# A decoder layer on one core: preparation in chunks, q loaded ahead of the Wo write, and a passage between the two stages with its own banks

## The diff under test

At the start the q weight and the first block of x are loaded in four pieces each, with a semaphore for each piece; ScalarE and VectorE split weight and x piece by piece, and the first two projection steps of block 0 run interleaved, piece by piece. Wo gets places of its own in the region of the attention tiles, so that the k and q loads of block 0 are issued ahead of the Wo write; the first write to `p1` waits for the Wo write. In the passage the out-projection of block 0 uses four banks and its splitting on ScalarE and VectorE moves into the last softmax; the scan goes ahead of the first norm; the turns, squares and sums of the last block's attention, and its scaling on GpSimd, move into the first feed-forward block; the w1 load is waited for in halves, and the loads of the passage change their order.

```diff
@@ -155,10 +155,12 @@
         w_b = sb("c", "w_b", [P, 2 * D], BF16)
         restart()
-        wo_hi = sb("c", "wo_hi", [P, KC, D], F32R)
+        w_raw = sb("c", "w_raw", [P, 3, KC, D], F32)
+        spot["c"] += G * H * 4
         wo_lo = sb("c", "wo_lo", [P, KC, D], F32R)
         spot["c"] -= KC * D * 4
-        w_raw = sb("c", "w_raw", [P, 4, KC, D], F32)
+        wo_raw = sb("c", "wo_raw", [P, KC, D], F32)
+        wo_hi = sb("c", "wo_hi", [P, KC, D], F32R)
         restart()
         woh = sb("x", "woh", [P, KC, D], F32R)
...
@@ -260,6 +265,9 @@
         def weight_part(m, k, w, part):
             return w[:, m, k, :] if m < 3 else (wo_hi, wo_lo)[part][:, k, :]
+        def weight_raw(m):
+            return w_raw[:, m, :, :] if m < 3 else wo_raw[:]
+
         def rsqrt(step, y, x, t1, t2):
             step(nc.vector.tensor_scalar(y.bitcast(I32), x.bitcast(I32), -0.5, RSQRT_MAGIC, ALU.mult, ALU.add))
...
@@ -292,14 +300,14 @@
             return slice(r * D, (r + 1) * D)
         def proj_bank(i, t):
-            return ps_o[:] if later(i) else ps_f[:, t % 2, :]
+            return ps_o[:] if later(i) else (ps_f[:, 0, :], ps_f[:, 1, :], ps_t[:], ps_o[:])[t]
         def scan_bank(i, t):
-            return ps_o[:] if t % 2 and later(i) else ps_t[:]
+            return ps_o[:] if t % 2 else ps_t[:]
         def x2_bank(i, t):
-            return ps_t[:] if t % 2 == 0 else ps_o[:] if later(i) else ps_f[:, 1, :]
+            return ps_o[:] if t % 2 else ps_t[:]
         def phase_a(eng, body):
...
@@ -373,7 +381,7 @@
             def first_half_load(i):
-                hold(*([(s_ps, at(i, 16, 0))] if later(i) else [(zeroed, 2), (wo_wr, 32)]),
+                hold(*([(s_ps, at(i, 16, 0))] if later(i) else [(zeroed, 2)]),
                      *f_written(i, (0, 1, 5, 6, 7)))
                 k2_load(i)
                 q_load(i, 0)
...
@@ -412,10 +420,11 @@
                 sp.dma_start((w1_scr, w2_scr)[u][i], w_in[:]).then_inc(wt_wr, 16)
             def qkvo_load(m):
-                sp.dma_start(w_raw[:, 3 - m, :, :], w_qkvo[m]).then_inc(wraw_ld[m], 16)
-
-            qkvo_load(0)
-            sp.dma_start(x_raw[:, 0, :, :], xt_in[0]).then_inc(xa_ld, 16)
+                sp.dma_start(weight_raw(m), w_qkvo[m]).then_inc(wraw_ld[m], 16)
+
+            for k in range(KC):
+                sp.dma_start(w_raw[:, 0, k, :], w_qkvo[0, :, k, :]).then_inc((*wq_part, wraw_ld[0])[k], 16)
+                sp.dma_start(x_raw[:, 0, k, :], xt_in[0, :, k, :]).then_inc((*x_part, xa_ld)[k], 16)
             qkvo_load(1)
             w_load(0, 0)
             qkvo_load(2)
...
@@ -442,9 +451,9 @@
                     v2_load(i - 1)
                 w_write(i, 0)
                 w_load(i, 1)
+                first_half_load(i)
                 if not later(i):
                     wo_write()
-                first_half_load(i)
                 if do_2:
                     o_write(i - 2)
...
@@ -474,17 +483,22 @@
             sp.dma_start(xb[:], x_t[0]).then_inc(xb_ld, 16)
             v2_load(NSB - 1)
             hold((s_ps, at(NSB, 16, 0)))
-            for part in (slice(0, NSB // 2), slice(NSB // 2, NSB)):
+
+            def w1_load(n):
+                part = slice(n * NSB // 2, (n + 1) * NSB // 2)
                 sp.dma_start(w1[:, part, :, :].rearrange("p i k n -> p i (k n)").bitcast(F32),
-                             w1_scr[part].rearrange("i p n -> p i n")).then_inc(w1_ld, 16)
+                             w1_scr[part].rearrange("i p n -> p i n")).then_inc(w1_ld[n], 16)
+
+            w1_load(0)
+            hold((ot_hi, 1), (ot_lo, 1), (cx_sq, TT))
+            load_first(1)
+            dbd_load(NSB - 1)
+            w1_load(1)
             o_write(NSB - 2)
-            dbd_load(NSB - 1)
             hold((av_ps, at(NSB, 16, 0)))
             for n, part in enumerate((slice(0, NSB // 2), slice(NSB // 2, NSB))):
                 sp.dma_start(w2[:, n * HC // 2:(n + 1) * HC // 2, :].rearrange("p (i r) d -> p i (r d)", r=2).bitcast(F32),
                              w2_scr[part].rearrange("i p n -> p i n")).then_inc(w2_ld[n], 16)
-            hold((ot_hi, 1), (ot_lo, 1), (op_ps, TT), (cx_sq, TT))
-            load_first(1)
             hold((x2_done, TT))
             sp.dma_start(xb[:], x_t[1]).then_inc(xb_ld, 16)
             o_write(NSB - 1)
...
@@ -527,8 +541,6 @@
                 for k in range(KC):
                     if n % 4 == 0 and not later(i):
                         pe.wait_ge(wtr_lo, n + k + 1)
-                    if n == 0 and not later(i):
-                        pe.wait_ge(xt_lo, k + 1)
                     for w, xx in ((wh, xth), (wh, xtl), (wl, xth)):
                         last = nc.tensor.matmul(ps_f[:, n % 2, :], w[:, n // 4, k, cols], xx[:, par, k, :],
                                                 start=(k == 0 and xx is xth and w is wh),
...
@@ -587,9 +599,25 @@
                     pe.wait_ge(const_ok, 5)
                 nc.tensor.matmul(sums_bank(u, r), blk[:], w_b[:, half(r)], start=True, stop=True).then_inc(wt_ps, 1)
+            def project_first():
+
+                for k in range(KC):
+                    pe.wait_ge(wtr_lo, k + 1)
+                    pe.wait_ge(xt_lo, k + 1)
+                    for n in range(2):
+                        for w, xx in ((wh, xth), (wh, xtl), (wl, xth)):
+                            last = nc.tensor.matmul(ps_f[:, n, :], w[:, 0, k, n * P:(n + 1) * P], xx[:, 0, k, :],
+                                                    start=(k == 0 and xx is xth and w is wh),
+                                                    stop=(k == KC - 1 and w is wl))
+                        if k == KC - 1:
+                            last.then_inc(f_ps, 1)
+
             def body(i, par, do_2, do_1):
                 for n in range(12):
-                    project(i, n, par)
+                    if later(i) or n >= 2:
+                        project(i, n, par)
+                    elif n == 0:
+                        project_first()
                     if do_2 and n in AT_MIX:
                         mix(i - 2, AT_MIX.index(n), 0, G // 4)
                     if do_1 and n in AT_SCORES:
...
@@ -613,8 +641,10 @@
                         pe.wait_ge(f_ev, at(NSB, 12, 0))
                 elif later(i):
                     pe.wait_ge(y_done, at(i, TT, t))
-                elif t >= 2:
-                    pe.wait_ge(y_done, t - 1)
+                elif t == 2:
+                    pe.wait_ge(wt_gs, 4 * NSB)
+                elif t == 3:
+                    pe.wait_ge(av_cp, 4 * (NSB - 1))
                 rows = slice(t * P, (t + 1) * P)
                 for k in range(KC):
                     for a, w in ((oth, woh), (oth, wol), (otl, woh)):
...
@@ -631,8 +661,8 @@
                 if t == 0:
                     pe.wait_ge(cx_sq, at(i, TT, TT))
                     pe.wait_ge(scanned, at(i, 8, 8))
-                elif not later(i):
-                    pe.wait_ge(z_done, t)
+                    if not later(i):
+                        pe.wait_ge(y_done, TT)
                 elif t == 1:
                     pe.wait_ge(y_done, at(i, TT, TT))
                 else:
...
@@ -657,10 +687,9 @@
             def up(i, j):
+                if not later(i) and j % (HC // 2) == 0:
+                    pe.wait_ge(w1_ld[j // (HC // 2)], 16)
                 if j == 0:
-                    if not later(i):
-                        pe.wait_ge(w1_ld, 32)
-                        pe.wait_ge(y_done, TT)
                     pe.wait_ge(xx_hi, at(i, TT, TT))
                     pe.wait_ge(xx_lo, at(i, TT, TT))
                 if j >= 2 or later(i):
...
@@ -761,19 +790,22 @@
         @block.scalar
         def _(act):
             def w_upper(m, k):
-                if k == 0:
+                if m == 0:
+                    act.wait_ge((*wq_part, wraw_ld[0])[k], 16)
+                elif k == 0:
                     act.wait_ge(wraw_ld[m], 16)
-                nc.scalar.activation(weight_part(m, k, wh, 0), w_raw[:, 3 - m, k, :], ACT.Copy,
+                nc.scalar.activation(weight_part(m, k, wh, 0), weight_raw(m)[:, k, :], ACT.Copy,
                                      scale=QSCALE if m == 0 else 1.0).then_inc(wtr_hi, 1)
             def x_upper(i, par, k):
-                if k == 0:
+                if not later(i):
+                    act.wait_ge((*x_part, xa_ld)[k], 16)
+                elif k == 0:
                     act.wait_ge(xa_ld, at(i, 16, 16))
                 nc.scalar.activation(xth[:, par, k, :], x_raw[:, par, k, :], ACT.Copy).then_inc(xt_hi, 1)
             for k in range(KC):
                 w_upper(0, k)
-            for k in range(KC):
                 x_upper(0, 0, k)
             for k in range(KC):
                 w_upper(1, k)
...
@@ -896,20 +928,16 @@
             exps(NSB - 1, 1)
             mixed(NSB - 2, 0)
             mixed(NSB - 2, 1)
-            exps(NSB - 1, 2)
             for k in range(KC):
                 ctx_square(0, k)
```

(52 more changed lines are left out.)

## The program it belongs to

```python
x = layernorm(x + attention(x))   # q, k, v = x@Wq.T, x@Wk.T, x@Wv.T; for every token a softmax over
                                  # 32 x 32 scores between its own heads; diff = att1 - lam*att2; diff @ v;
                                  # divided by its root mean square; @ Wo.T + bo
x = layernorm(x + xattn(x, ctx))  # r = decay*r + ctx*ctx along the sequence (a scan); x * r
x = layernorm(x + ffn(x))         # h = relu(x @ w1.T)**2; h / rms(h) @ w2.T; w1 and w2 are ternary by
                                  # groups of 64, with their scales
```

## Baseline

| | before |
|---|---|
| measured, median of 3 runs | 1162.05 us (1158.12 to 1164.16) |
| profiled execution, its own time | 1160.84 us |
| span of that execution in the trace | 1159.0 us |
| TensorE matmuls, busy | 1042.1 us (90%) |
| VectorE, busy | 926.5 us (80%) |
| ScalarE, busy | 565.7 us (49%) |
| GpSimd, busy | 243.5 us (21%) |
| mean granted TensorE clock, of full speed | 0.956 |

### One profiled run, no edit

How to read it: one execution, slowest core, us unless ns; L and a number is a source line. 1 busy time by engine, 2 the same in 40 slices (tenths; PEclk the granted TensorE clock), 3 DMA queues, 4 the chain that set the end, 5 groups by cost and what they waited for, 6 DMA issues and landing times.

```text
span 1159.0 us, 20344 instructions
## 1 busy us (share of the span) xinstructions
PE 1042.1 (90%) x6992; PEld 825.5 (71%) x7008; DVE 926.5 (80%) x1668; ACT 565.7 (49%) x866; POOL 243.5 (21%) x237
## 2 busy tenths in 40 slices
PE   6799999899998998443799999999999999999994
PEld 5577676676776776333688888888888888888883
DVE  4368888888888999968678797997979969789555
ACT  5323333343433342310656666575665675656672
POOL 5211252525252525050602002020020010200000
PEclk9899999999999999666799999999999999999997
DMA  7967696859596868786321311412114113100010
GB/s 279 279 159 174 141 239 142 238 140 241 140 244 143 205 148 203 199 239 227 122 42 37 74 37 36 109 36 67 42 36 109 36 34 74 37 34 4 1 37 36
DMA packets 165671, 139.71 MB, mean 121 GB/s; under 512 B 139872, under 2 KB 139872, under 8 KB 159456
## 3 DMA queue, kind: packets, MB, share of 16 engines
q1 hardware_dynamic: 94432, 113.57, 35.8%
q10 hardware_dynamic: 71168, 25.17, 8.6%
HBM read 82.09 MB, written 52.43 MB: 116 GB/s over the span
## 4 chain that ended last, share of the span: by engine, by line
PE 64%; DVE 20%; ACT 5%; issue 4%; DMA 3%; SPq 2%; POOL 1%; ACTq 1%; DVEq 0%; POOLq 0%
PE ps_f L670 20%; PE ps_s L686 19%; PE ps_f L533 9%; PE ps_o L621 7%; PE ps_s L550 5%; DVE row_sum L1012 2%; DVE sc L995 1%; DVE row_max L998 1%; DVE st L989 1%; SPq L389 1%; DVE o_sb L1045 1%; PE ps_f L621 1%; DVE st L1023 1%; DVE sc L993 1%; DVE xtl L961 1%
## 5 line engine op out<-in xcount | busy, mean ns | idle before, releaser
L670 PE MATMUL ps_f<-x2h,w 128*128 128x512 f32 x512 | 204.8, 400 | 1.6 <-DVE x2l L1193 1.6
L670 PE MATMUL ps_f<-x2l,w 128*128 128x512 f32 x512 | 201.4, 393 | 0.0
L686 PE MATMUL ps_s<-w,hh 128*128 128x512 f32 x500 | 196.6, 393 | 0.0
L686 PE MATMUL ps_s<-w,hl 128*128 128x512 f32 x500 | 194.9, 390 | 0.0
L533 PE MATMUL ps_f<-xth,wh 128*128 128x512 f32 x384 | 159.4, 415 | 12.9 <-DVE xtl L961 9.6
L1201 DVE TENSOR_TENSOR hl<-h_sb,hh 128x512 fp32r<-128x512 f32 x128 | 95.5, 746 | 94.5 <-ACT hh L885 94.4
L533 PE MATMUL ps_f<-xtl,wh 128*128 128x512 f32 x384 | 150.6, 392 | 0.0
L533 PE MATMUL ps_f<-xth,wl 128*128 128x512 f32 x384 | 150.6, 392 | 0.0
L550 PE MATMUL ps_s<-qbd,k 128*32 128x128 f32 x2048 | 125.1, 411 | 17.7 <-DMA qbd<-q_scr 17.4
L1391 POOL TENSOR_TENSOR xb<-xb,bob 128x512 f32<-128x512 f32 x32 | 47.4, 1512 | 430.5 <-DMA xb<-in_x 430.5
L550 PEld LDWEIGHTS ps_s<-qbd,k 128*32 128x32 f32 x2048 | 83.4, 147 | 54.1 <-DMA qbd<-q_scr 15.4
(11 more groups left out here) (134 smaller groups left out, 1807.1 us busy)
## 6 DMA issues: line engine op xcount, KB each, us to landing
x_raw<-in_x_turned SPq DMA_DIRECT2D x8, 1024.0 KB, 7.5
q_scr<-f_sb ACTq DMA_DIRECT2D x32, 256.0 KB, 3.8
k_scr<-f_sb ACTq DMA_DIRECT2D x32, 256.0 KB, 2.6
w_scr<-w_in SPq DMA_DIRECT2D x16, 512.0 KB, 5.2
v_scr<-f_sb ACTq DMA_DIRECT2D x32, 256.0 KB, 5.6
k<-k_scr SPq DMA_DIRECT2D x8, 1024.0 KB, 8.0
qbd<-q_scr SPq DMA_DIRECT2D x128, 64.0 KB, 4.2
v<-v_scr SPq DMA_DIRECT2D x64, 128.0 KB, 5.6
```

The lines of the kernel that those rows point to most:

```text
L670: last = nc.tensor.matmul(ps_f[:, j % 2, :], w1[:, j // 2, k, (j % 2) * P:(j % 2 + 1) * P], xx[:, k, :], start=(k == 0 and xx is x2h), sto ...
L686: last = nc.tensor.matmul(ps_s[:, t, :], a[:, j % 4, t * P:(t + 1) * P], w2[:, j, :], start=(j == 0 and a is hh), stop=(j == HC - 1 and a ...
```

## On the chip

Change in run time: -1.1%.

The kernel after the change takes 1149.21 us (median of 4 runs, 1146.96 to 1153.26); beside it the kernel before took 1163.11 us. The ratio is 0.9888, 95% interval 0.9842 to 0.9934: about 14 us less, 8 to 18 by the interval. The forecast was 1137 us, with a range up to 1149.

A forecast was written before the change was run, and what follows sets the result against it. TensorE was taken to bound the loops, and the chain it waits on to count where the change touches; 10 + 16 + 4 - 3 - 4 = 23 us, and a little for a higher clock, gave 1137 us, range 1125 to 1149.

The forecast's parts named there:

- the start's gain: Start: the scores of block 0 come about 10 us earlier, by quartered loads and a shorter wait for q.
- the first block's loss: First feed-forward block: 4 us gained from GpSimd's bias, about 3 given back for turns and 4 for a queued load.
- a higher clock: Whole kernel: a little more than the summed 23 us, some 2 us, from TensorE's granted clock.
- the gain from loading in pieces: Start: with q weight and x in quarters, the first matmul comes near 6, about 3.5 us earlier.
- the price of the turns in the first block: First feed-forward block: four turns, squares and sums now share it with ScalarE and VectorE, costing about 3 us.
- The passage gets some 16 us shorter: Passage: out-projection beside the softmax, hidden exponentials, and turns and squares moved out start the first feed-forward block 16 us earlier.
- the 9 us for it: Passage: VectorE's idle time for the 13.68 us out-projection goes, some 9 us; its four additions, about 5.6 us, stay.
- hidden exponentials: Passage: about 3 us more go where exponentials are hidden by the out-projection running beside the softmax.
- GpSimd's wait (4 us): First feed-forward block: the wait for GpSimd, whose scaling held up the bias until 574.8, goes, about 4 us.
- a late load: First feed-forward block: the next attention load, behind the last attention output's write, may make ScalarE wait about 4 us.
- The danger that the prediction named: First feed-forward block: late load makes ScalarE hold TensorE over 20 us, passage gains only its turns; about 1168 us; slower 0.04.

## Review

### Why the prediction named the right causes and expected too much

The change made the kernel about 14 us faster (1149.2 us against 1163.1), and two things did it. First, the k and q loads of block 0 no longer wait for the Wo write: alone, this takes 10.8 us off (interval 8.0 to 13.5), and the scores of block 0 start at 50.3 instead of 56.5 (at 49.3 in the kernel after). Second, the passage, from the last eviction of a v projection to the first feed-forward matmul, is 12.7 us shorter (93.0 against 105.7), and the first feed-forward block gives 5.6 of that back (88.6 against 83.1); with the Wo write put back, all the rest of the change takes 6.5 us off (4.8 to 8.3). The two timed parts add up to 17 us, inside the interval of the whole, 8 to 18. The direction was forecast rightly, but 1137 us was too low by 12, and the range ended just short of what was measured. No single step carries the miss: the start's gain was put 2.8 us too high and the passage's 3.3, the first block's loss 2.6 too low, and 2 us were put to a higher clock, which gave nothing. The steps that failed are the gain from loading in pieces (3.5 us forecast, nothing measured), the passage's price for GpSimd's work beside VectorE's (not in the sum, 3 us shown) and the price of the turns in the first block (3 us forecast, 5.7 of waits shown).

Point by point:

- *TensorE is bound in the loops, and the waits at the start and in the passage decide.* Right. The seven feed-forward blocks after the first took 519.0 to 519.2 us in the traces of all kernels tried, and TensorE's busy time stayed at 1042 us.

- *The scores of block 0 start about 10 us earlier, 3.5 of it by loading q weight and x in pieces.* The 7.2 us that the trace shows are the Wo write: TensorE's wait for the q of block 0 fell from 8.4 to 0.9 us. The pieces gave nothing at the eighth projection step, after which the k load goes out: its eviction stands at 34.4, against 34.1 before. The first matmul did start at 7.7 instead of 9.6. But the k weights, behind eight issues instead of two, were split from 14.4 on instead of 10.6; ScalarE works in order, so its first eviction came at 16.5 instead of 14.4, and TensorE waited 1.8 us for the bank. The prediction followed the first operand and not what the issues behind it do to the next one. In six traces with the pieces the first matmul started at 6.5 to 8.0 and the eighth eviction stood at 33.4 to 35.4, on both sides of the 34.1 and 34.2 of the two without them. With the Wo write moved and no pieces, the 10.8 us are all there by the timed runs. Why those runs gain more than the 6 to 7 us at the scores stays open: the rest of stage A varies by 4.4 us between single executions.

- *The passage gets some 16 us shorter.* It was 12.7. The mechanism was right: with the out-projection put back behind the softmax the passage grew by 7.4 us, and VectorE stood idle 9.2 us for it. So was the 9 us for it: VectorE's waits for the out-projection, 9.5 us before, are all gone. What the sum left out is GpSimd. Before, its scaling ran while VectorE waited, and only its bias ran beside VectorE's work; now VectorE is busy beside both, and its instructions are stretched there: a step of 0.19 us took 1.2, a subtraction of 1.23 took 2.26, eight scans of 4.75 took 5.7 to 7.2. With that GpSimd work cut to one column, in the kernel with the attention difference loaded first, the passage was 4.2 us shorter. In the kernel after, the stretches that can be seen come to 4.4 us; in the kernel before (a weighting of 0.75 us that took 1.17, a subtraction of 0.69 that took 1.63) they come to 1.4. So some 3 us of the gain were turned into contention. The Trainium skill, SBUF — State Buffer, section Who interferes with whom, says that a VectorE instruction with two inputs in SBUF contends with a GpSimd instruction that reads SBUF, that scalar forms in its two-port modes can too, and that reductions on this chip do not. The trace agrees in that a reduction of 1.22 us took 1.21 right beside GpSimd's steps. Two smaller things: where 3 us were forecast for hidden exponentials, VectorE's waits for them were 1.7 in all and fell by 1.1, and a wait of 1.2 us for the squares of the attention block before, which no term named, went too. What the scan ahead of the first norm is worth, no run shows.

- *A load that the sum did not name.* The load of the last attention difference stood behind 17.8 us of other issues, and TensorE waited 14.9 us for it, so the missing gain could have been lost there. With it issued first, TensorE's wait fell to 10.4 us, VectorE's wait of 1.4 us behind it went, and the passage was 1.4 us shorter and no more. TensorE's wait was the long one, but VectorE ended last.

- *The first block loses GpSimd's wait (4 us) and gives back 3 for the turns and 4 for a late load: 3 net.* It gave back 5.6, and this step failed too: the turns were priced too low. The wait for GpSimd did go, but the one that replaced it is as long: TensorE waited 2.0 us for the turns and 3.7 for VectorE's addition behind them, since a turn on VectorE, a square on ScalarE and a sum on VectorE wait for each other in every chunk, between the two engines' steps for the hidden chunk (ScalarE waited 4.6 us for these turns and sums). 3.4 us more were lost where TensorE turns the next block's feed-forward input; on the chain to it stands ScalarE's wait of 2.4 us for the late attention load, where 4 had been put; no run moved that load alone. (The danger that the prediction named, that this load would hold TensorE for over 20 us, did not come.) With the turns put back the block took 83.1 us, as before the change: TensorE waited 3.6 us for GpSimd's bias again, and the waits of 2.0 and 3.4 us were not there. The price of the move was 5.6 us in that pair, and the block took 88.6 to 91.3 us in all five traces with the turns in it. The upper end of these is the clock: where the block took 91.2 and 91.3, TensorE's granted clock in it was 0.90 instead of 0.96, and its busy time 83.6 and 83.7 us instead of 79.4.

- *A little more for a higher clock, some 2 us.* The mean granted clock rose from 0.956 to 0.964, but TensorE's busy time did not fall, and the out-projection took 13.9 us after an idle stretch, and 13.7 before. No gain can be put to it.

By the prediction's terms: 10 + 16 + 4 - 3 - 4, and 2 for the clock, made 25; the traces of the two kernels show 7.2 + 12.7 - 5.6 = 14.3.

### What to carry to other kernels

When idle time of one engine is filled, look at what the neighbours did in that time: here GpSimd's work cost VectorE 1.4 us while VectorE waited through part of it, and 4.4 once VectorE was busy throughout. Work moved from a passage into a loop is not free because the loop has slack on average: a chain of short steps that alternates between two engines costs by its order, here 5.6 us for work that had kept VectorE busy for about 5 us in the passage. A load cut into pieces started the first consumer earlier (7.7 instead of 9.6 us), but the load behind it came later (14.4 instead of 10.6), so the consumer after next has to be followed too.

### What the runs showed of the hardware

A short VectorE instruction can take about a microsecond longer beside GpSimd: a step on 64 elements a partition went from 0.19 or 0.20 to 1.22 us, and back when GpSimd's instructions had one column. Not every instruction is stretched: VectorE's additions from PSUM took 0.67 and 0.68 us beside GpSimd's scaling, and 0.69 without. Instructions of SyncE that start transfers were slow when much was under way: four issues of the attention output took 17.8 us right behind the first w1 load, v and the context in the passage, 5.3 us when they were issued 20 us later, and 5.9 us when the same four were issued for block 0. After TensorE's wait of 3.3 or 3.4 us in the first feed-forward block its granted clock stood at 0.50 (1.2 GHz) for 2 to 6 us in four of the five traces with the turns there, and at 1.00 (2.4 GHz) in the kernel after: the same wait did not always bring the same clock.
